# AdaLN attention block: the softmax sums reach the token rows by 32x32 turns on VectorE instead of copies and transposes on ScalarE and TensorE

## The chip, the cores and the metric

One Trainium2 chip, all 8 cores. Each core works on two of the sixteen sequences by itself; the cores exchange nothing. The metric is the device time of the slowest core in microseconds (us). Engine names in the profile: PE is TensorE's matmul, PEld its weight load, DVE is VectorE, ACT is ScalarE, POOL is GpSimd, SP is SyncE, which issues the DMAs. Li in a row is line i of the kernel before.

## The reference

The input is 16 sequences of 512 tokens by 256 channels, in float32. `mod` is six rows of 256 per sequence, made from a small condition vector.

```python
h = layernorm(x) * (1 + ca) + sa
q, k, v = split(h @ in_proj.T)              # 16 heads of 16 channels
attn = softmax(causal(q @ k.T / 4))         # over 512 keys
x = x + ga * ((attn @ v) @ out_proj.T)
h = layernorm(x) * (1 + cb) + sb
h_prev = h shifted by one token
r = sigmoid((mu_r*h + (1-mu_r)*h_prev) @ W_r.T)
k = (mu_k*h + (1-mu_k)*h_prev) @ W_k.T
x = x + gb * r * (square(relu(k)) @ W_v.T)
```

The layer norms run over the 256 channels. ga and gb are gates whose absolute value is at least 0.25.

## The kernel before

A core has two sequences (b = 0, 1), each cut into two halves of 256 queries (j = 0, 1). These four are the stages s = 2b + j of the attention. An odd stage attends to 512 keys, an even one to 256. The second half of the network, after the output projection, runs over five chunks c: stages 0, 1 and 2 are a chunk each, and stage 3 is two chunks of 128 tokens (c = 3, 4).

All five engines follow one list of steps written out by hand, the string `SCHEDULE`. An engine takes from it, in the order of the list, the steps that it has a function for, and each function waits on semaphores for what it needs. An engine never passes a step that waits. The steps that matter here:

- `max s u`: TensorE computes masked scores for the row maxima (L498, L510), and VectorE reduces them (L846 in even stages, L854 in odd ones). An odd stage has 16 of them. `max_t s` turns the maxima (L520), VectorE writes them (L861), and SyncE sends them by DMA into a row of `Qs` (L376). `score s 0 0` waits for that DMA.
- `proj b which j`: TensorE makes a projection (L473), ScalarE and VectorE split it in two pieces (L669, L836), and SyncE spreads the pieces by six DMAs into `Qs` and `Ks` (`stack`, L361 and L366). `max s 0` waits for them.
- `score s o v`: TensorE makes score blocks, transposed (L535), for one octet o of the 16 heads, ScalarE takes the exponential into `PT` (L683), and GpSimd zeroes the causal triangle in the first three of an octet (`mask`, L1005).
- `pv s o par`: TensorE multiplies the weights with the values (L555). The values carry sixteen columns of ones, so each head has 32 rows in the result: 16 channels, then its softmax sum. The bank holds four heads of a parity in 4 x 32 partitions, and 2 x 256 queries. ScalarE copies it to `oT` (L692).
- `head_t s t`: TensorE transposes `oT` with the identity (L564, four transposes), so that tokens lie on the partitions. VectorE takes the reciprocal of the sums (L868) and multiplies (L874).
- `attn_t c`: TensorE transposes the result back (L573), ScalarE copies it to `aT` (L706).
- `out_proj c`: TensorE multiplies `aT` with the gated projection (L581), VectorE adds x (L880).
- `stats2 c`, `norm2 c`, `xn2_t c`, `mix c`: second norm. VectorE makes the moments (L776, L780, L783), GpSimd the power -1/2 (L1012), VectorE normalizes (L794), TensorE transposes (L598), ScalarE scales (L716), VectorE makes the two mixtures (difference L322, then L907 four times, those of `key` first and those of `rec` last).
- `rec c`, `key c`, `value c`, `finish c`: the channel mix (L581, L608), with the output stored by DMA (L396).

All results of TensorE go through one ring of eight PSUM banks. `bank_plan` walks the list once and gives each step the bank, or the pair of adjacent banks for `max` and `score`, that was filled longest ago:

```python
first = min(firsts, key=lambda w: sorted(filled_at[w:w + count], reverse=True))
```

TensorE's step then waits until the engine that took the bank's former content is through with it. A `pv` step keeps its bank until `pv s o 1` is taken.

Of the kernel before, what the change touches and what calls it, by code (L numbers as in the profile page):

```python
# [71 lines left out]
max 3 14; score 2 0 2; max 3 15; head_t 1 0; out_proj 0; max_t 3; score 2 1 0; mask 2 0; score 2 1 1-2; mod_t 1;
head_t 1 1; pv 2 0 0-1; attn_t 1; mask 2 1; fold 1; score 3 0 0; stats2 0; score 3 0 1; pv 2 1 0-1; score 3 0 2;
mask 3 0; norm2 0; score 3 0 3-4; head_t 2 0; out_proj 1; head_t 2 1; score 3 0 5; stats2 1; score 3 0 6; score 3 1 0;
attn_t 2; xn2_t 0; score 3 1 1; pv 3 0 0-1; score 3 1 2-4; norm2 1; mask 3 1; mix 0; xn2_t 1; out_proj 2; stats2 2;
rec 0; score 3 1 5-6; key 0; mix 1; norm2 2; pv 3 1 0-1; xn2_t 2; value 0; head_t 3 0-1; finish 0; key 1; attn_t 3;
# [989 lines left out]
```

## Time and profile before

| what | us |
|---|---|
| median of three runs | 139.22 (138.80 to 139.79) |
| the profiled execution | 140.06 |
| its span on the slowest core (core 0) | 138.3 |
| spans of the other cores | 134.1 to 136.7 |

The span runs from the first to the last instruction of the core. The profiled execution's own time is 1.76 us more than its span, and 0.84 us more than the median of the runs. The granted TensorE clock of core 0 is 0.982 of full speed over the whole span.

### The profile page before, as it was taken

Reading aid. Unit: us, or ns where it says so; the run is one execution under the profiler, and the core shown is the slowest. Engines: PE = TensorE matmul, PEld = TensorE weight load, DVE = VectorE, ACT = ScalarE, POOL = GpSimd, SP = SyncE. Lnnn points to the kernel's source line nnn. Section 1 sums busy time; section 2 is a strip of 40 time slices with the busy share of each in tenths; the row PEclk is TensorE's granted clock in tenths of the full one; section 3 lists DMA queues with packets and bytes.
Section 4 is the critical chain, followed back from the end, with each engine's and each line's share of the span. In section 5 each row is a group of like instructions: output and inputs, shape, how many; then the busy total and the mean of one; then the engine's idle time right before and its main releaser. Section 6 shows DMA issues by size and latency. Waiting matters only on the chain.

```text
span 138.3 us, 3258 instructions; the slowest of 8 cores (134.1 to 138.3 us)
## 1 busy us (share of the span) xinstructions
PE 128.8 (93%) x1288; PEld 95.8 (69%) x1288; DVE 97.6 (71%) x187; ACT 80.1 (58%) x117; POOL 43.5 (31%) x74
## 2 busy tenths in 40 slices
PE   6799899988999989997999899999999999999990
PEld 2257788856676656865666667778778678888880
DVE  6645817796499999867889957717795454495962
ACT  6953465670239245199725934899899842606540
POOL 5593013654005411041420751499251300011000
PEclk9999998996899999999999999999999999999999
DMA  3896696940648100069005000000000000100104
GB/s 89 198 171 225 222 270 226 369 137 6 228 154 278 37 0 0 17 223 284 28 7 155 5 0 0 14 0 5 0 0 5 0 0 0 76 2 5 57 19 152
DMA packets 9726, 12.66 MB, mean 92 GB/s; under 512 B 872, under 2 KB 7408, under 8 KB 9584
## 3 DMA queue, kind: packets, MB, share of 16 engines
q1 hardware_dynamic: 9568, 12.46, 30.5%
q8 instruction: 10, 0.16, 0.5%
q14 instruction: 4, 0.03, 0.1%
q10 hardware_dynamic: 144, 0.00, 0.1%
HBM read 4.98 MB, written 1.05 MB: 44 GB/s over the span
## 4 chain that ended last, share of the span: by engine, by line
PE 70%; DVE 14%; DMA 10%; ACT 2%; issue 1%; POOL 1%; SPq 0%; DVEq 0%; ACTq 0%
PE ring L581 19%; PE ring L555 13%; PE ring L473 9%; DVE rmax L854 9%; PE ring L535 8%; PE ring L498 7%; PE ring L608 5%; DMA mod_sb<-mod_w 4%; DMA xin<-x 3%; DVE rmax L846 3%; DMA Ks<-post_area 2%; PE ring L564 2%; PE ring L510 2%; PE ring L573 2%; PE ring L598 1%
## 5 line engine op out<-in xcount | busy, mean ns | idle before, releaser
L683 ACT ACTIVATE PT<-ring 128x1024 f32<-128x1024 f32 x40 | 38.7, 1036 | 3.1 <-PE ring L535 2.8
L854 DVE TENSOR_REDUCE rmax<-ring 128x2 f32<-128x768 f32 (+1 forms) x32 | 32.6, 1084 | 4.2 <-PE ring L510 4.1
L1005 POOL TENSOR_SCALAR_AFFINE_SELECT PT<-PT 128x512 f32<-128x512 f32 (+1 forms) x24 | 19.0, 804 | 38.3 <-ACT PT L683 38.1
L498 PE MATMUL ring<-Ks,Qs 64*128 64x256 f32 (+3 forms) x128 | 21.1, 380 | 2.6 <-DVE rmax L846 1.0
L555 PE MATMUL ring<-PT,Va 128*32 128x256 f32 (+1 forms) x384 | 19.4, 346 | 0.1
L535 PE MATMUL ring<-Qs,Ks 64*128 64x256 f32 (+1 forms) x192 | 18.7, 304 | 0.5 <-ACT PT L683 0.2
L473 PE MATMUL ring<-hT,qk_sb 128*128 128x256 f32 x64 | 17.1, 420 | 0.2 <-ACT hT L649 0.2
L1012 POOL TENSOR_TENSOR rs<-nw,powers 128x2 f32<-128x2 f32 (+1 forms) x9 | 6.4, 714 | 34.3 <-DVE nw L783 34.3
L555 PEld LDWEIGHTS ring<-PT,Va 128*32 128x32 f32 x384 | 12.1, 110 | 6.3 <-ACT PT L683 1.0
L535 PEld LDWEIGHTS ring<-Qs,Ks 64*128 64x128 f32 x192 | 13.2, 186 | 4.0 <-issue 1.9
L846 DVE TENSOR_REDUCE rmax<-ring 128x6 f32<-128x768 f32 x16 | 14.6, 950 | 1.9 <-PE ring L510 1.8
L498 PEld LDWEIGHTS ring<-Ks,Qs 64*128 64x128 f32 x128 | 11.1, 188 | 6.9 <-issue 4.0
L473 PEld LDWEIGHTS ring<-hT,qk_sb 128*128 128x128 f32 x64 | 12.8, 206 | 2.9 <-ACT hT L649 0.7
L669 ACT ACTIVATE post_area<-ring 128x512 fp32r<-128x512 f32 x8 | 4.8, 595 | 14.0 <-PE ring L473 14.0
L510 PE MATMUL ring<-mask_k,mask_q 64*128 64x64 bf16 (+1 forms) x192 | 12.3, 205 | 0.0
L794 DVE TENSOR_SCALAR norm_area<-xin,mv,rs 128x256 f32<-128x256 f32 x12 | 6.3, 563 | 6.8 <-POOL rs L1012 6.8
L907 DVE SCALAR_TENSOR_TENSOR post_area<-post_area,small_sb,h 128x256 f32<-128x256 f32 (+1 forms) x20 | 7.7, 444 | 4.2 <-PE ring L581 2.1
L836 DVE TENSOR_TENSOR post_area<-ring,post_area 128x512 fp32r<-128x512 f32 x8 | 5.4, 686 | 6.7 <-ACT post_area L669 6.7
L692 ACT ACTIVATE oT<-ring 128x512 f32<-128x512 f32 x8 | 4.8, 600 | 8.4 <-PE ring L555 8.4
L510 PEld LDWEIGHTS ring<-mask_k,mask_q 64*128 64x128 bf16 x192 | 5.7, 95 | 4.5 <-issue 1.6
L421 PE MATMUL ring<-aT 128*128 128x512 bf16 x22 | 7.2, 476 | 1.3 <-DVE aT L932 1.3
L725 ACT ACTIVATE post_area<-ring 128x512 f32<-128x512 f32 (+1 forms) x5 | 2.6, 510 | 9.6 <-PE ring L608 9.6
(81 smaller groups left out, 184.9 us busy)
## 6 DMA issues: line engine op xcount, KB each, us to landing
Ks<-post_area SPq DMA_DIRECT2D x12, 256.0 KB, 2.9
Qs<-post_area SPq DMA_DIRECT2D x12, 256.0 KB, 2.9
xin<-x SPq DMA_DIRECT2D x4, 256.0 KB, 5.4
gated_w<-mod_w SPq DMA_DIRECT2D x1, 1024.0 KB, 7.5
late_sb<-late_w SPq DMA_DIRECT2D x4, 256.0 KB, 3.9
out<-post_area SPq DMA_DIRECT2D x3, 256.0 KB, 2.0
mod_sb<-mod_w SPq DMA_DIRECT2D x1, 512.0 KB, 5.8
gate_sb<-gate_rows SPq DMA_DIRECT2D x2, 256.0 KB, 3.6
```

Of the source, the lines that this page charges most:

```text
L421: mm(free_bank(("warm", k)), warm_b[:, 0:P], warm_b[:, :], start=True, stop=True)
L473: last = mm(bankt[:, i * JQ:(i + 1) * JQ], qk_sb[:, which, c, i * P:(i + 1) * P], hT[b][:, c, j * JQ:(j + 1) * JQ], start=(c == 0), stop=( ...
L498: mm(ring[:, banks[par], at:at + w], Qs[b][rows, n, q * P:(q + 1) * P], Ks[b][rows, n, 0:w], start=(at == 0), stop=False, skip_group_check ...
L510: last = mm(diagonal, mask_q[rows, half, :], masks, start=False, stop=True, skip_group_check=True)
L535: last = mm(ring[:, banks[par], at:at + n], Ks[b][rows, NP * o + hh, kb * P:(kb + 1) * P], Qs[b][rows, NP * o + hh, j * JQ + q0:j * JQ + q ...
L555: last = mm(OT[CT * hh:CT * (hh + 1), base + JQ - n:base + JQ], Va[b][:, kb, head_of(par, NP * o + hh), :], PT[:, pt_slot(s, o, v), par, a ...
L581: last = mm(bankt[:, t * E:(t + 1) * E], actT[:, c, t * P:(t + 1) * P], w[:, c, :], start=(c == 0), stop=(c == EC - 1))
L683: fn(PT[:, k % PT_PAIRS, :, :], pair(("score", s, o, v)), ACT.Exp, scale=SCALE).then_inc(taken["act"], 1)
L846: v.tensor_reduce(out=rmax[:, s, :, u:H:PAIRS].rearrange("p t a -> p a t"), in_=banks[:, :, 0:3 * P].rearrange("p a (t k) -> p a t k", t=3 ...
L854: v.tensor_reduce(out=rmax[:, s, qh, n:H:PAIRS], in_=banks[:, :, 0:(qh + 3) * P], axis=AX.X, op=ALU.max)\
L907: last = v.scalar_tensor_tensor(out=dst[:, e, cols], in0=dif[:, e, cols], scalar=mu_sb[:, which, e:e + 1], in1=h2[:, e, at:at + n], op0=AL ...
L1005: g_.affine_select(out=part, in_=part, compare_op=ALU.is_ge, fill=0.0, base=0, pattern=[[0, 2], [0, heads], [1, P]], channel_multiplier=-1 ...
```

## The change

VectorE has an instruction that transposes each 32 x 32 block of a tile in place of the whole. The result of `pv` has its heads in groups of exactly 32 partitions, so such a turn puts 32 tokens on the partitions of each group and the channels and the sum of a head side by side.

- `pv s o 1` is taken by VectorE: one turn of the 128 x 512 bank into `oT`. The wait for `pv_full` and the place in the list, which were ScalarE's, become VectorE's.
- `head_t` becomes `heads s o`, a step of VectorE alone: the reciprocal of 16 sums, the multiplication of 256 elements, and a turn of 128 x 256 back into `aT`. It follows each stage's two turns, one `heads` for each octet.
- `attn_t`, all TensorE transposes of these steps (eight `head_t` and five `attn_t`) and ScalarE's two kinds of copies are gone. The banks that these steps used are no longer claimed.
- `out_proj c` waits for VectorE's two turns back of its stage. For stages 1 to 3, the turn back waits until `out_proj` of the stage before has been filled.
- The channels now leave in their natural order, so the host no longer permutes the projection's rows.
- Apart from the dropped steps the order of the list is kept.

```diff
-score 1 0 0-1; pv 0 1 0-1; score 1 0 2; max 2 6; score 1 0 3; stack 1 0 1; head_t 0 0; score 1 0 4; max 2 7;
-score 1 0 5; head_t 0 1; score 1 0 6; max 3 0; ...
+score 1 0 0-1; pv 0 1 0-1; score 1 0 2; max 2 6; score 1 0 3; stack 1 0 1; heads 0 0; score 1 0 4; max 2 7; score 1 0 5;
+heads 0 1; score 1 0 6; max 3 0; ...
...
-            plan[opened] = plan[step] = (banks, fills, give(banks, "act"), freed)
+            plan[opened] = plan[step] = (banks, fills, give(banks, "dve"), freed)
...
-                wait_taken("attn_t", c)
+                pe.wait_ge(attn_ready, OCTETS * (CHUNKS[c][0] + 1))
...
-                fn(oT[:, o, :, :].rearrange("p a q -> p (a q)"), ring[:, PLAN[("pv", s, o, par)][0][0], :], ACT.Copy)\
-                    .then_inc(taken["act"], 1)
...
-                fn(aT[:, :, cols], bankt[:, 0:EC * n].rearrange("p (e q) -> p e q", e=EC), ACT.Copy).then_inc(took, 1)
...
+            def pv(s, o, par):
+
+                if par == 0:
+                    return
+                dve.wait_ge(pv_full, pv_index(s, o, par) + 1)
+                if s > 0:
+                    dve.wait_ge(attn_ready, OCTETS * (s - 1) + o + 1)
+                v.transpose(oT[:, o, :], ring[:, PLAN[("pv", s, o, par)][0][0], :]).then_inc(taken["dve"], 1)
+
+            def heads(s, o):
+
+                k = OCTETS * s + o + 1
+                dve.wait_ge(taken["dve"], PLAN[("pv", s, o, 1)][2][1])
+                turned = oT[:, o, :].rearrange("p (a i c) -> p a i c", a=2, c=CT)
+                v.reciprocal(rec_w[:, o, :, :], turned[:, :, :, D]).then_inc(rec_ready, 1)
+                if (s, o) == (0, 0):
+                    dve.wait_ge(filled, PLAN[("xn_t", B - 1, 0)][1])
+                dve.wait_ge(rec_ready, k)
+                v.tensor_tensor(attn[:, o, :].rearrange("p (i a d) -> p i a d", a=2, d=D), turned[:, :, :, 0:D],
+                                rec_w[:, o, :, :].unsqueeze(3).to_broadcast([P, 2, JQ // CT, D]), ALU.mult).then_inc(weighted, 1)
+                if s > 0:
+                    dve.wait_ge(filled, PLAN[("out_proj", s - 1)][1])
+                dve.wait_ge(weighted, k)
+                v.transpose(aT[:, o, :], attn[:, o, :]).then_inc(attn_ready, 1)
```

## Rows read from the trace of the kernel before

**Rows 1.** The page: busy time of each engine, and the chain by engine.

```profile
PE 128.8 (93%) x1288; PEld 95.8 (69%) x1288; DVE 97.6 (71%) x187; ACT 80.1 (58%) x117; POOL 43.5 (31%) x74
...
PE 70%; DVE 14%; DMA 10%; ACT 2%; issue 1%; POOL 1%; SPq 0%; DVEq 0%; ACTq 0%
```

**Rows 2.** Stretches: length; busy PE, PEld, DVE, ACT, POOL; clock, DMA share, GB/s.

```profile
41.00:54.00 13.00, 12.32 (x161) 8.27 (x159) 12.77 (x14) 7.46 (x9) 4.06 (x5) 1.00 0.30 97
...
72.00:78.00 6.00, 5.70 (x82) 3.61 (x80) 5.95 (x7) 3.96 (x6) 1.78 (x2) 1.00 0.36 94
...
90.00:98.00 8.00, 8.00 (x99) 6.38 (x94) 4.19 (x11) 7.34 (x10) 6.31 (x8) 1.00 0.01 2
```

**Rows 3.** Groups by line and shape: busy, mean ns, idle before.

```profile
L564 PE MATMUL ring<-ident,oT 128*128 128x128 f32 x32 | 4.8, 279 | 0.0
...
L573 PE MATMUL ring<-ident,norm_area 128*128 128x128 f32 x16 | 2.6, 283 | 0.0
...
L692 ACT ACTIVATE oT<-ring 128x512 f32<-128x512 f32 x8 | 4.8, 600 | 8.4 <-PE ring L555 8.4
...
L836 DVE TENSOR_TENSOR post_area<-ring,post_area 128x512 fp32r<-128x512 f32 x8 | 5.4, 686 | 6.7 <-ACT post_area L669 6.7
...
L874 DVE TENSOR_TENSOR norm_area<-ring,rec_w 128x256 f32<-128x256 f32 x8 | 3.4, 425 | 0.3
...
L868 DVE RECIPROCAL rec_w<-ring 128x16 f32<-128x16 f32 x8 | 2.0, 251 | 0.3 <-PE ring L564 0.2
```

**Rows 4.** The chain in order of time: start, length, what.

```profile
115.68 0.88 PE ring L564 x8
...
118.29 0.44 PE ring L573 x4
```

**Rows 5.** Timeline, 53 to 66 us: start, length, engine, line.

```profile
53.33 1.81 DVE L846 TENSOR_REDUCE rmax<-ring 128x6 f32<-128x768 f32 x2
...
55.20 0.49 PE L498 MATMUL ring<-Ks,Qs 64*128 64x128 f32 x4
...
55.75 1.99 PE L473 MATMUL ring<-hT,qk_sb 128*128 128x256 f32 x8
...
65.50 0.44 PE L498 MATMUL ring<-Ks,Qs 64*128 64x384 f32 x2 [0.86 <-DMA Ks<-post_area]
```

**Rows 6.** Timeline, 71 to 84 us.

```profile
71.15 10.22 DVE L854 TENSOR_REDUCE rmax<-ring 128x2 f32<-128x768 f32 x10 [0.62 <-PE ring L510]
...
75.13 5.87 ACT L683 ACTIVATE PT<-ring 128x1024 f32<-128x1024 f32 x6
...
75.28 0.50 PE L535 MATMUL ring<-Qs,Ks 64*128 64x256 f32 x4
...
79.90 3.23 PE L555 MATMUL ring<-PT,Va 128*32 128x256 f32 x64
```

**Rows 7.** Timeline, 87 to 92 us, and one stretch of 0.4 us.

```profile
87.25 0.41 DVE L861 SCALAR_TENSOR_TENSOR mT<-ring,mT 16x256 fp32r<-16x256 f32 x1
...
87.69 1.06 SPq L376 DMA_DIRECT2D Qs<-mT  x2
...
90.64 0.95 PE L535 MATMUL ring<-Qs,Ks 64*128 64x128 f32 x12
...
89.60:90.00 0.40, 0.40 (x16) 0.19 (x7) 0.37 (x2) 0.40 (x1) 0.40 (x1) 1.00 0.09 26
```

**Rows 8.** Timeline, 99 to 112 us.

```profile
99.38 3.23 PE L555 MATMUL ring<-PT,Va 128*32 128x256 f32 x64
...
99.85 1.51 DVE L794 TENSOR_SCALAR norm_area<-xin,mv,rs 128x256 f32<-128x256 f32 x2 [0.89 <-POOL rs L1012]
...
102.27 2.05 DVE L907 SCALAR_TENSOR_TENSOR post_area<-post_area,small_sb,h 128x256 f32<-128x256 f32 x4
...
105.68 1.89 PE L581 MATMUL ring<-late_sb,post_area 128*128 128x256 f32 x8
...
111.79 0.73 DVE L794 TENSOR_SCALAR norm_area<-xin,mv,rs 128x256 f32<-128x256 f32 x2
```

More of the change, by code:

```diff
@@ L72 @@
[L72 to L76, printed above, removed]
@@ L77 @@
-mix 2; attn_t 4; rec 1; out_proj 3; stats2 3; value 1; out_proj 4; norm2 3; stats2 4; norm2 4; mix 3; key 2; xn2_t 3;
-rec 2; finish 1; xn2_t 4; mix 4; value 2; key 3; rec 3; key 4; value 3; finish 2; rec 4; finish 3; value 4; finish 4
+score 1 0 0-1; pv 0 1 0-1; score 1 0 2; max 2 6; score 1 0 3; stack 1 0 1; heads 0 0; score 1 0 4; max 2 7; score 1 0 5;
+heads 0 1; score 1 0 6; max 3 0; stack 1 1 1; score 1 1 0; max 3 1; score 1 1 1; load 12; max 3 2-3; score 1 1 2;
+max_t 2; pv 1 0 0; max 3 4-7; pv 1 0 1; score 1 1 3; max 3 8; score 1 1 4; gate_load; max 3 9; fold 0; score 1 1 5;
@@ new lines @@
+max 3 10; score 1 1 6; max 3 11; score 2 0 0; max 3 12-13; score 2 0 1; pv 1 1 0-1; max 3 14; score 2 0 2; max 3 15;
+heads 1 0; out_proj 0; max_t 3; score 2 1 0; mask 2 0; score 2 1 1-2; mod_t 1; heads 1 1; pv 2 0 0-1; mask 2 1; fold 1;
+score 3 0 0; stats2 0; score 3 0 1; pv 2 1 0-1; score 3 0 2; mask 3 0; norm2 0; score 3 0 3-4; heads 2 0; out_proj 1;
+heads 2 1; score 3 0 5; stats2 1; score 3 0 6; score 3 1 0; xn2_t 0; score 3 1 1; pv 3 0 0-1; score 3 1 2-4; norm2 1;
+mask 3 1; mix 0; xn2_t 1; out_proj 2; stats2 2; rec 0; score 3 1 5-6; key 0; mix 1; norm2 2; pv 3 1 0-1; xn2_t 2;
@@ L79 @@
+value 0; heads 3 0-1; finish 0; key 1; mix 2; rec 1; out_proj 3; stats2 3; value 1; out_proj 4; norm2 3; stats2 4;
+norm2 4; mix 3; key 2; xn2_t 3; rec 2; finish 1; xn2_t 4; mix 4; value 2; key 3; rec 3; key 4; value 3; finish 2; rec 4;
+finish 3; value 4; finish 4
 """
@@ L95 @@
 TAKEN_BY = {"mod": "dve", "mod_t": "dve", "gate": "act", "xn_t": "act", "proj": "dve", "values": "act", "max": "dve",
-            "max_t": "dve", "score": "act", "head_t": "dve", "attn_t": "act", "out_proj": "dve", "xn2_t": "act", "key": "act",
+            "max_t": "dve", "score": "act", "out_proj": "dve", "xn2_t": "act", "key": "act",
             "rec": "act", "value": "dve"}
@@ L759, in _ @@
             run({"silu": silu, "xn_t": xn_t, "gate": gate,
-                 "values": values, "proj": proj, "fill": fill, "max_t": max_t, "score": score, "pv": pv,
-                 "attn_t": attn_t, "xn2_t": xn2_t, "key": key, "rec": rec, "norm1": norm1, "norm2": norm2})
+                 "values": values, "proj": proj, "fill": fill, "max_t": max_t, "score": score,
+                 "xn2_t": xn2_t, "key": key, "rec": rec, "norm1": norm1, "norm2": norm2})
         @block.vector
```

55 lines of the change are left out of this document (8 added, 47 removed).

## The prediction

> **What bounds the kernel now.** I read the page first [rows 1]. TensorE is busy for 93% of the span and makes up 70% of the chain that ended last, so TensorE work that goes away looks like time gained. VectorE has 14% of that chain and 71% of the span. An average hides the stages, so the table of stretches came next [rows 2]. From 41 to 54 us VectorE is busy for 12.77 of 13.00 us, and from 72 to 78 us for 5.95 of 6.00: these are the reductions of the two odd stages, and there VectorE is the bound or shares it. From 90 to 98 us TensorE has no gap and ScalarE is at 7.34 of 8.00; VectorE has room (4.19). The reader is to see two kinds of stretch: those where VectorE has no room and gets more work, and those where TensorE and ScalarE have none and get less. The groups by shape gave the prices [rows 3], the chain in order of time what a removed group costs on the path [rows 4], and timelines of four places who waits for whom [rows 5 to 8]. The granted clock is 1.00 in every stretch shown, so TensorE runs at 2.4 GHz there.
>
> **What is removed.** 48 transposes of TensorE: 32 of L564 and 16 of L573 [rows 3]. Their mean of 280 ns is mostly latency that overlaps. In the chain, eight take 0.88 us and four 0.44 [rows 4], so a group of four costs 0.44 us where TensorE is the bound, 5.3 us for all twelve groups' worth. Two groups (head_t 0 0 and 0 1) lie ahead of the wait of 0.86 us for a DMA at 65.50 [rows 5], and attn_t 0 lies ahead of a wait for VectorE's reductions. Nine groups or 4.0 us are left on the path. ScalarE loses eight copies of 0.60 us [rows 3] and five copies into aT of about the same length.
>
> **What is added.** Per stage, VectorE gets two turns of 128x512 out of PSUM and two of 128x256 within SBUF. The trace has no such instruction. The nearest row is L836, which reads 128x512 from the ring and takes 686 ns; for 256 elements it is L874 with 425 ns [rows 3]. The two differ by 0.26 us for 256 elements, so 512 elements can't go below 0.52 us at that rate, my lower bound. The upper bound is the slowest that VectorE shows per element: the pair at 99.85 took 1.51 us for 2 x 256 elements [rows 8]. I take 0.69 and 0.42, as all VectorE rows of these sizes that run alone lie there. The reciprocal (0.25) and the multiplication (0.42) stay, so VectorE gains 4 x 2 x 1.11 = 8.9 us, and a whole heads step takes about 0.25 + 0.42 + 0.42 plus two handovers of 0.03: 1.15 us.
>
> **Term 1, the turn of pv 0 0: +0.6.** It stands behind max 1 15 and ahead of max 2 0 in VectorE's list. VectorE comes out of its full stretch at 53.33 and reduces max 2 0 and 2 1 until 55.14 [rows 5]. The matmul of max 2 4 needs the banks of max 2 1 and starts at 55.20, the projection behind it at 55.75. A turn in front of these reductions moves both by up to 0.69, less an overlap of 0.08 between successive VectorE instructions. The projection feeds ScalarE, then six DMAs, for the last of which TensorE waits at 65.50. So the delay arrives in full; what TensorE saves by head_t 0 0 and 0 1 only makes that wait longer. ScalarE's saved copy isn't on this way.
>
> **Term 2, the turn of pv 1 0: +1.0.** VectorE reduces without a gap from 71.15 for 10.22 us [rows 6]. The turn comes after max 3 7, whose reduction ends about four of these steps later, at 75.3, so the bank of pv 1 0 is free at 75.9. Score 1 1 4, which now starts at 75.28, takes that bank (it was ScalarE's copy that freed it before). That is 0.7 late. The ring then matters: as attn_t 0 no longer claims a bank, the max and score steps behind it change pairs, and following the rule of the longest ago filled, max 3 10 comes to wait for the exponential of score 1 1 4 instead of a reduction. Exponentials take 0.98 (5.87 for 6), reductions 1.02, and by this alternation pv 1 1 starts at 80.9 instead of 79.90. The bounds are 0.6 (VectorE's own delay) and 1.5.
>
> **Term 3, from pv 1 1 to score 3 0 0: -0.2.** Three groups are gone here (head_t 1 0, 1 1, attn_t 1), 1.3 us of TensorE. But score 3 0 0 needs the maxima by DMA. VectorE writes them at 87.25, SyncE issues at 87.69, the data move until 90.0, and TensorE starts at 90.64 [rows 7]: a slack of 0.6. VectorE now has the turn of pv 1 1 (0.69) ahead of max 3 14 and the turn back in heads 1 0 (0.42) ahead of the maxima. VectorE waited for TensorE ahead of max 3 14 and ahead of out_proj 0, so I estimate that of 1.1 us about 0.4 arrives. The maxima land at 90.4 on the old scale, and TensorE, which would be there at 89.3, waits for them. Of 1.3 us, 0.2 to 0.3 is kept.
>
> **Term 4, from score 3 0 0 to the end of pv 3 0: -0.7.** TensorE needs 8.7 us from 90.64 to 99.38 [rows 7, 8] and loses three groups (1.3); ScalarE is the other bound there and loses four copies, of which two (attn_t 1 and pv 2 1) lie between the exponentials. pv 3 0 waits for the exponential of score 3 0 6, so ScalarE sets it: 0.7 us earlier. norm2 0 is covered: it waits for GpSimd's fold, and xn2_t 0 comes later.
>
> **Term 5, the turn of pv 3 0: +1.0.** Behind it on VectorE stand norm2 1 and mix 0. They ran beside pv 3 0, from 99.85 on, and ended at 104.32, with rec 0 at 105.7 [rows 8]. Now VectorE stands still until pv 3 0 ends (t0 = 102.6 on the old scale), turns until t0 + 0.75, normalizes in 0.73, takes 0.7 for the difference (a row of 512) and 2.05 for the four mixtures: rec 0 can start at t0 + 4.3 instead of t0 + 3.2. For the norm I took the row at 111.79, 0.73 for two, and not the one at 99.85, 1.51 for two: GpSimd ran a mask beside that one and nothing beside the other [rows 8], and at t0 + 0.75 GpSimd waits for the next exponential. With 1.51 the term is 1.8.
> The Trainium skill, SBUF — State Buffer, section "Who interferes with whom", has the rule behind these two rows: a VectorE instruction in a two-port mode and a GpSimd instruction take one port pair in turns, the later one blocked to the end of the earlier. By that rule the pair of norms would pay the 1.8 if a mask starts first; the trace agrees with the rule in the two rows.
>
> **Term 6, the tail: -1.2.** head_t 3 (0.88) and attn_t 3 and 4 (0.44) are on the chain [rows 4]. Behind pv 3 1 TensorE has xn2_t 2, value 0, key 1 and rec 1, some 5.8 us (a group of eight as at 105.68 is about 1.75), before out_proj 3. VectorE's value 0 and the two heads steps end 5.2 after pv 3 1, so they are hidden, with 0.6 to spare. Without that cover they would cost 2.9.
>
> **The sum.** 0.6 + 1.0 - 0.2 - 0.7 + 1.0 - 1.2 = +0.5. Against the profiled execution, 140.06, that is 140.6. It lies 0.84 above the median of the runs, so for the median I say 139.22 + 0.5 = 139.7.
>
> **The rivals.**
> A. TensorE's stream decides everywhere and VectorE's extra work is hidden. For it: 93% and 70% [rows 1], VectorE at 71%. Against it: 12.77 of 13.00 and 5.95 of 6.00 [rows 2], and an engine that takes its list in order. In full it gives 139.2 - 4.0 = 135.2; halfway (terms 2 and 5 don't come) 137.7. Chance 0.22.
> The Trainium skill, VectorE: DVE Perf Modes, section "The three transpose paths", speaks for A: it has 390 ns for a 128x128 bf16 transpose on TensorE and 311 ns for VectorE's 32x32 blocks, and its rules call the latter the fastest for blocks. No run here shows either figure.
> B. The other side: a turn costs more than a row of its size, as every 32 columns must be collected before one leaves. Place: the four turns of 512 in terms 1, 2, 3 and 5, each ahead of something late, and one turn back in term 3. At 1.4 us for 512 and 0.8 for 256 they add 0.7 four times and 0.4, and 0.3 in the tail: +3.5, or 143.2. It decides from about 0.9 us for 512, where the sum passes 1.4. For it: nothing in the trace says what a turn costs. Against it: rows of quite different operations have the same 0.69 and 0.42. Chance 0.2.
> C. The turn costs what I take, but waits are dearer: the ring in term 2 costs 1.5, the norm in term 5 pays for GpSimd, and a clock that falls in the new waits isn't needed for it. +0.5 + 0.5 + 0.8 = +1.8, or 141.0. Chance 0.12.
> That the change doesn't do what it says can be left out: by the diff no TensorE transpose of these steps stays.
>
> **How the numbers follow.** My forecast, 138.2 to 140.6, has 0.46. Two runs of this kernel can tell about 1% (1.4 us) from no change; the bounds are 137.8 and 140.6. Faster is A, 0.22; same is 0.46; slower is B and C, 0.32. The range goes to the half of A, 137.4, and into B up to a turn of about 1.2 us, 142.4; the far parts of A and B stay outside with some 0.1 each.
>
> **What would show each step.** Turns of about 0.7 and 0.42 us (B if above 0.9). A wait of about 1.5 us for the DMA ahead of max 3 0, at 66.1 instead of 65.5. pv 1 1 starting 1.6 after the old 79.9. A wait of TensorE for a DMA ahead of score 3 0 0 with SyncE's issue as the cause. A gap of TensorE ahead of xn2_t 1 and rec 0, with VectorE's L794 and mixture as releasers. No gap ahead of out_proj 3. If max 3 0 and pv 1 1 come on time, terms 1 and 2 were wrong and A gains.

## The result and the profile after

The changed kernel takes 141.66 us (median of 4 runs, 141.24 to 142.54), where the kernel before took 139.5 in the same session. The ratio is 1.0204 with a 95% interval of 1.0125 to 1.0282, so it is slower, by 1.3 to 2.8%. The forecast was 139.7 with a range of 137.4 to 142.4: the range held, the likeliest value was 2 us too low. The ratios of this document leave out executions in which one die ran slower as a whole, while the medians count all.

The profiled execution of the changed kernel took 141.24 us, with a span of 139.4 on its slowest core. First its page, the lines that answer to [rows 1], with the line of the granted clock in 40 slices.

```profile
PE 125.8 (90%) x1240; PEld 91.2 (65%) x1240; DVE 105.3 (76%) x203; ACT 74.3 (53%) x104; POOL 43.2 (31%) x74
...
PEclk9999999995999999999569999999999999999999
...
PE 53%; DVE 27%; DMA 11%; issue 3%; ACT 3%; POOL 1%; SPq 0%; ACTq 0%; DVEq 0%
```

TensorE lost 3.0 us of work, VectorE gained 7.7, and VectorE's share of the chain went from 14% to 27%. The line of the clock has a 5 and a 6 in the middle (the 5 further left, at some 31 us, lies ahead of the edit's first step, and the kernel before has such a dip there as well). The table of stretches on the same core (core 5) says where (length; busy PE, PEld, DVE, ACT, POOL; granted clock, DMA share, GB/s).

```profile
64.00:66.00 2.00, 1.18 (x16) 1.12 (x16) 1.49 (x3) 0.98 (x3) 0.00 (x0) 0.89 0.42 130
66.00:68.00 2.00, 2.00 (x19) 1.42 (x17) 1.68 (x3) 1.77 (x2) 0.92 (x1) 0.50 0.00 0
68.00:70.00 2.00, 2.00 (x20) 1.12 (x22) 1.88 (x2) 1.27 (x3) 0.81 (x2) 0.50 0.04 8
70.00:72.00 2.00, 2.00 (x27) 0.85 (x22) 0.41 (x1) 0.28 (x2) 0.64 (x1) 0.50 0.00 0
72.00:74.00 2.00, 1.75 (x30) 0.96 (x22) 0.93 (x2) 0.00 (x0) 0.00 (x0) 0.91 0.19 31
74.00:83.00 9.00, 8.05 (x118) 5.20 (x122) 9.00 (x11) 5.61 (x6) 3.52 (x3) 1.00 0.28 57
...
91.00:99.00 8.00, 7.04 (x104) 5.26 (x98) 6.47 (x14) 6.36 (x8) 7.44 (x9) 1.00 0.02 6
```

From 66 to 72 us the granted clock is 0.50, TensorE's lower level of 1.2 GHz. "Busy" is 2.00 of 2.00 there, because everything takes longer, not because more is done. The same place in the kernel before (core 0, its slowest), in its table of stretches:

```profile
66.00:70.00 4.00, 3.97 (x57) 2.52 (x59) 3.95 (x4) 3.20 (x4) 1.85 (x3) 1.00 0.04 13
```

57 matmuls in 4 us there, 39 in the changed kernel's four. From 91 to 99 us the mark of a shift of load is to be seen against [rows 2]: VectorE 6.47 of 8.00 instead of 4.19, and TensorE no longer without a gap.

The groups by shape, which answer to [rows 3]: busy, mean ns, idle before. The turns out of PSUM take 708 ns, the turns back 445.

```profile
L837 DVE STREAM_TRANSPOSE oT<-ring 128x512 f32<-128x512 f32 x8 | 5.7, 708 | 6.4 <-PE ring L555 6.4
...
L848 DVE TENSOR_TENSOR norm_area<-oT,rec_w 128x256 f32<-128x256 f32 x8 | 4.2, 520 | 0.3
L853 DVE STREAM_TRANSPOSE aT<-norm_area 128x256 f32<-128x256 f32 x8 | 3.6, 445 | 0.7
```

The timeline of TensorE and VectorE from 52 to 66 us, which answers to [rows 5]: the turn of pv 0 0 ahead of the reductions, and the wait ahead of max 3 0, now 2.05 us.

```profile
52.05 0.70 DVE L837 STREAM_TRANSPOSE oT<-ring 128x512 f32<-128x512 f32 x1
...
55.07 1.99 PE L473 MATMUL ring<-hT,qk_sb 128*128 128x256 f32 x8
...
64.83 0.45 PE L498 MATMUL ring<-Ks,Qs 64*128 64x384 f32 x2 [2.05 <-DMA Ks<-post_area]
```

From 69 to 83 us, which answers to [rows 6]:

```profile
69.42 3.15 PE L555 MATMUL ring<-PT,Va 128*32 128x256 f32 x32
...
73.07 4.08 DVE L820 TENSOR_REDUCE rmax<-ring 128x2 f32<-128x768 f32 x4 [2.27 <-PE ring L510]
...
77.07 0.70 DVE L837 STREAM_TRANSPOSE oT<-ring 128x512 f32<-128x512 f32 x1
...
77.20 0.50 PE L535 MATMUL ring<-Qs,Ks 64*128 64x256 f32 x4 [0.23 <-DVE rmax L820]
...
82.23 3.23 PE L555 MATMUL ring<-PT,Va 128*32 128x256 f32 x64
```

32 matmuls take 3.15 us at the lower clock; the 64 of pv 1 1 take 3.23 at the higher. VectorE, full in this stretch before, now waits 2.27 us for TensorE at 73.07. And score 1 1 4, at 77.20, waits for a reduction and not for the turn ahead of it.

From 89 to 93 us, which answers to [rows 7]: the maxima, their DMA, and a wait of 0.96 us of TensorE.

```profile
89.88 0.39 DVE L827 SCALAR_TENSOR_TENSOR mT<-ring,mT 16x256 fp32r<-16x256 f32 x1
...
90.30 1.08 SPq L376 DMA_DIRECT2D Qs<-mT  x2
...
92.96 0.95 PE L535 MATMUL ring<-Qs,Ks 64*128 64x128 f32 x12 [0.96 <-DMA Qs<-mT]
```

From 100 to 109 us, which answers to [rows 8]: VectorE waits for pv 3 0, turns, normalizes, mixes, and rec 0 waits for it.

```profile
100.85 3.23 PE L555 MATMUL ring<-PT,Va 128*32 128x256 f32 x64 [0.42 <-ACT PT L666]
...
104.14 0.72 DVE L837 STREAM_TRANSPOSE oT<-ring 128x512 f32<-128x512 f32 x1 [2.01 <-PE ring L555]
...
104.78 0.69 DVE L760 TENSOR_SCALAR norm_area<-xin,mv,rs 128x256 f32<-128x256 f32 x2
...
106.19 1.84 DVE L885 SCALAR_TENSOR_TENSOR post_area<-post_area,small_sb,h 128x256 f32<-128x256 f32 x4
...
108.17 1.96 PE L564 MATMUL ring<-late_sb,post_area 128*128 128x256 f32 x8 [0.48 <-DVE post_area L885]
```

One core is not enough here. The cores reach max_t 1 at times 3 to 4 us apart (50.2 to 54.0 us in the kernel before, 49.7 to 52.8 in the changed one), as their loads come in, and that hides a change of 1 us in the span. So all comparisons below are lengths between landmarks that the timeline of each of the eight cores shows: the starts of max_t 1, max 3 0, max_t 3, score 3 0 0 and rec 0, and the end of TensorE's last matmul. The median of the eight cores, in us, with the smallest and largest total:

```
                  max_t 1 to  max 3 0 to  max_t 3 to  score 3 0 0  rec 0 to   total, least to most
                  max 3 0     max_t 3     score 3 0 0 to rec 0     the end
before            11.30       20.87       4.27        15.04        29.23      80.7  80.6 to 80.9
changed           11.89       23.18       4.56        15.22        28.06      82.95 81.6 to 83.5
e1_filled         12.17       20.97       4.56        15.22        28.06      80.97 80.95 to 81.0
e2_before_moved   11.30       25.58       4.51        15.41        29.23      86.0  83.1 to 87.2
e3_turn00         11.28       22.35       4.31        15.22        28.06      81.2  80.2 to 82.9
e4_turn30         11.91       23.23       4.55        14.65        28.09      82.45 81.2 to 82.9
e5_score_first    11.89       22.86       4.57        15.22        28.10      82.6  82.15 to 83.3
e6_three_moves    11.29       22.34       3.95        15.05        28.09      80.7  79.9 to 82.6
e7_turn10_twice   11.84       21.57       4.54        15.22        28.06      81.3  81.2 to 84.1
e8_half_filled    11.66       20.96       4.58        15.22        28.20      80.6  80.5 to 80.7
e9_turns_placed   11.09       21.33       3.97        15.05        28.72      80.2  79.5 to 81.1
e10_six_again     11.81       20.97       4.57        15.22        28.81      81.5  80.5 to 82.3
e11_late_moves    11.71       20.97       3.97        15.04        29.36      81.1  79.8 to 82.0
```

The second column is where the time went: 2.31 us in the changed kernel's median core, 1.0 to 2.7 on the single ones. On all eight cores TensorE waits 1.80 to 2.08 us ahead of max 3 0, and on all eight the granted clock then is 0.50 for some 3 to 7 us: on cores 0, 2 and 7 it falls in the wait itself, on the others 0.6 to 2 us behind max 3 0. In the kernel before the wait is 0.61 to 0.86 us and the clock stays at 1.00 on all eight. The other columns together are 0.11 us shorter than before (0.59 + 0.29 + 0.18 - 1.17).

### The profile page after: what moved, and what is told of

Same layout as the page of the kernel before. It is cut to its first block, busy times and chain, and to the rows that moved or that the text cites. A ratio compares the mean times of both kernels' runs of the same rounds, so it can differ in the third digit from the quotient of the medians.

```text
span 139.4 us, 3156 instructions; the slowest of 8 cores (134.9 to 139.4 us)
## 1 busy us (share of the span) xinstructions
PE 125.8 (90%) x1240; PEld 91.2 (65%) x1240; DVE 105.3 (76%) x203; ACT 74.3 (53%) x104; POOL 43.2 (31%) x74
## 4 chain that ended last, share of the span: by engine, by line
PE 53%; DVE 27%; DMA 11%; issue 3%; ACT 3%; POOL 1%; SPq 0%; ACTq 0%; DVEq 0%
DVE rmax L820 16%; PE ring L564 15%; PE ring L555 11%; PE ring L473 9%; PE ring L591 5%; PE ring L498 5%; PE ring L535 5%; DVE rmax L812 4%; DMA mod_sb<-mod_w 4%; DMA xin<-x 3%; DMA Ks<-post_area 2%; ACT PT L666 2%; DMA Qs<-mT 1%; DVE oT L837 1%; DVE post_area L885 1%
## 5 line engine op out<-in xcount | busy, mean ns | idle before, releaser
L498 PE MATMUL ring<-Ks,Qs 64*128 64x256 f32 (+3 forms) x128 | 22.2, 395 | 5.0 <-DMA Ks<-post_area 2.0
L555 PE MATMUL ring<-PT,Va 128*32 128x256 f32 (+1 forms) x384 | 20.8, 364 | 0.6 <-ACT PT L666 0.4
L498 PEld LDWEIGHTS ring<-Ks,Qs 64*128 64x128 f32 x128 | 11.6, 193 | 10.3 <-issue 6.2
L535 PEld LDWEIGHTS ring<-Qs,Ks 64*128 64x128 f32 x192 | 13.7, 192 | 4.7 <-issue 1.7
L473 PE MATMUL ring<-hT,qk_sb 128*128 128x256 f32 x64 | 16.6, 410 | 0.2 <-ACT hT L632 0.2
L837 DVE STREAM_TRANSPOSE oT<-ring 128x512 f32<-128x512 f32 x8 | 5.7, 708 | 6.4 <-PE ring L555 6.4
L564 PE MATMUL ring<-late_sb,post_area 128*128 128x256 f32 x32 | 7.8, 382 | 0.5 <-DVE post_area L885 0.5
L671 ACT ACTIVATE Ks<-kpat 128x1024 fp32r<-128x1024 f32 x8 | 8.0, 1044 | 0.0
```

What stands on the lines that cost most here:

```text
L473: last = mm(bankt[:, i * JQ:(i + 1) * JQ], qk_sb[:, which, c, i * P:(i + 1) * P], hT[b][:, c, j * JQ:(j + 1) * JQ], start=(c == 0), stop=( ...
L498: mm(ring[:, banks[par], at:at + w], Qs[b][rows, n, q * P:(q + 1) * P], Ks[b][rows, n, 0:w], start=(at == 0), stop=False, skip_group_check ...
L535: last = mm(ring[:, banks[par], at:at + n], Ks[b][rows, NP * o + hh, kb * P:(kb + 1) * P], Qs[b][rows, NP * o + hh, j * JQ + q0:j * JQ + q ...
L555: last = mm(OT[CT * hh:CT * (hh + 1), base + JQ - n:base + JQ], Va[b][:, kb, head_of(par, NP * o + hh), :], PT[:, pt_slot(s, o, v), par, a ...
L564: last = mm(bankt[:, t * E:(t + 1) * E], actT[:, c, t * P:(t + 1) * P], w[:, c, :], start=(c == 0), stop=(c == EC - 1))
L671: fn(Ks[b][:, 2 * part:2 * part + 2, :], kpat[:, :].unsqueeze(2).to_broadcast([P, 2, T]), ACT.Copy)\
```

## The experiments

My theory was then: without the clock, the terms of the prediction sum to about nothing; the longer wait ahead of max 3 0 brings TensorE to its lower clock, and that is the 2%. The rival: VectorE's stream behind max 3 0 is the loss, through the turn of pv 1 0 and the ring (term 2), and the clock only follows.

**e1_filled: work in the wait.** Spare matmuls into the bank that max 3 0 claims, ahead of its wait for the DMA.

```diff
+                if (s, u) == (3, 0):
+                    for _ in range(FILLERS):
+                        mm(ring[:, banks[0], 0:2 * P], mask_q[:, 0, :], mask_q[:, :, :].rearrange("p a q -> p (a q)"),
+                           start=True, stop=True)
+FILLERS = 14
```

> The changed kernel with one thing more: in the wait of TensorE ahead of max 3 0, after the banks are free and before the wait for the six DMAs, it makes 14 matmuls of 128x256 bf16 (two mask tiles, already in place) into the bank that max 3 0 overwrites. Nothing else moves. Theory 1, the clock: in the changed kernel TensorE stands still for 2.05 us at 62.8 and is granted half the clock from 66 to 72, which costs 2 to 2.6 us between max 3 0 and max 3 4 (7.67 us against 5.10 before). Then the granted clock stays at 1.00 here, that stretch is 5.1 to 5.4 us, and the time falls by 1.4 to 1.9% against the changed kernel, to within 0.5% of the kernel before. Theory 2, the longer way from max 3 0 to pv 1 1 comes from VectorE's queue and the ring: then the stretch stays above 7 us and the time within 0.4% of the changed kernel's, 1.02 of the kernel before.

The timeline and the table of stretches of core 0:

```profile
60.33 1.69 PE L497 MATMUL ring<-mask_q 128*128 128x256 bf16 x14 [0.51 <-ACT PT L675]
61.95 0.45 PE L507 MATMUL ring<-Ks,Qs 64*128 64x384 f32 x2
```

```profile
62.00:66.00 4.00, 3.96 (x55) 2.58 (x58) 3.49 (x4) 2.76 (x4) 1.68 (x2) 1.00 0.01 4
```

The clock stays at 1.00 behind max 3 0 on all eight cores and max 3 0 to max_t 3 takes 20.96 to 20.97 us on each, 0.1 more than before and 2.2 less than the changed kernel's median core. The fillers ran 0.28 us over. The four times, 137.45 to 151.16 us (median 139.73, 139.18 for before), lie too far apart for a ratio, so that the expected fall of 1.4 to 1.9% is not shown here but in e10_six_again. What the rival needs, a stretch that stays long at full clock, isn't there.

**e2_before_moved: the wait without the change.** The kernel before, with head_t 0 0 and 0 1 moved behind max 3 0, so that TensorE has less to do ahead of the same DMA.

```diff
-stack 1 0 1; head_t 0 0; score 1 0 4; max 2 7; score 1 0 5; head_t 0 1; score 1 0 6; max 3 0; stack 1 1 1; score 1 1 0;
-max 3 1; score 1 1 1; load 12;
+stack 1 0 1; score 1 0 4; max 2 7; score 1 0 5; score 1 0 6; max 3 0; stack 1 1 1; head_t 0 0; score 1 1 0;
+max 3 1; score 1 1 1; head_t 0 1; load 12;
```

> The kernel before, with the same work, but head_t 0 0 and head_t 0 1 moved behind max 3 0 and score 1 1 1, so that TensorE has 0.9 us less to do ahead of its wait for the six DMAs. No VectorE turn is in it. Theory 1, the clock: the wait grows from 0.86 to 1.7 us or more and the granted clock falls to half for some 6 us behind it, so max 3 0 to max 3 4 takes 7 us or more (5.10 before) and the time rises by 1 to 1.8%. Theory 2, the clock falls for another cause (more load of VectorE or of the chip): it stays at 1.00 and the time within 0.5%.

It took 145.71 us, ratio 1.0486 (1.0346 to 1.0627), where a rise of 1 to 1.8% was expected. Core 1, timeline and stretches:

```profile
65.34 0.44 PE L498 MATMUL ring<-Ks,Qs 64*128 64x384 f32 x2 [1.62 <-ACT PT L683]
```

```profile
66.00:70.00 4.00, 4.00 (x34) 2.77 (x32) 3.20 (x6) 2.05 (x2) 1.62 (x2) 0.60 0.02 4
70.00:74.00 4.00, 4.00 (x42) 1.99 (x40) 2.65 (x4) 1.28 (x2) 0.75 (x2) 0.54 0.00 0
```

The waits were 1.62 to 1.73 us and the clock fell on six of eight cores (cores 0 and 5 kept it), for 3 to 10 us. So no turn of VectorE is needed: a thinner stream ahead of that DMA does it to the old kernel too. How long it stays low and which cores are hit differs from core to core. The two cores that kept the clock are still 2.4 us slower than before (83.1 against 80.7), which is the price of the two moved groups and their banks, not of the clock. That price was not expected; the clock accounts for the other 2.9 us of the median core (86.0 against 83.1).

**e3_turn00: term 1 alone.** The turn of pv 0 0 becomes a step of its own, behind proj 1 0 1 in VectorE's list.

```diff
-pv 0 0 1; load 10; score 0 1 2; max 2 0-1; max_t 1; max 2 2-4; proj 1 0 1; max 2 5;
+pv 0 0 1; load 10; score 0 1 2; max 2 0-1; max_t 1; max 2 2-4; proj 1 0 1; turn 0 0; max 2 5;
```

> The changed kernel with the turn of pv 0 0 as a step of its own, moved from ahead of max 2 0 to behind proj 1 0 1 on VectorE; nothing else of the list moves, though the ring shifts as the bank is held longer. Theory 1 (term 1 of the prediction): the way from the reductions' start to max 3 0 is 0.6 us shorter, 24.2 instead of 24.8. TensorE then waits 1.3 to 1.6 us for the DMAs instead of 2.05; if the clock falls for the length of that wait it may stay up, and the time falls by 2 to 2.3%; if it falls all the same, by 0.4%. Rival: max 3 0 comes as late as before the move, as the DMAs are bound by something else, and the time is the same within 0.3%.

Max_t 1 to max 3 0 went from 11.89 back to 11.28 us: term 1 is 0.61, as forecast. The time was 141.06, ratio 1.0159 (1.0073 to 1.0246), as the clock still fell on six cores. Core 5 kept it, behind a wait of 1.53, and shows a price that was not expected (its timeline, and its table of stretches with the clock at 1.00):

```profile
61.13 0.44 PE L502 MATMUL ring<-Ks,Qs 64*128 64x384 f32 x2 [1.53 <-ACT PT L670]
...
71.55 0.50 PE L539 MATMUL ring<-Qs,Ks 64*128 64x256 f32 x4 [0.84 <-DVE oT L840]
```

```profile
62.00:66.00 4.00, 3.96 (x59) 2.38 (x60) 4.00 (x5) 3.22 (x4) 2.21 (x3) 1.00 0.02 4
```

The later turn holds its bank longer, the ring gives other banks to the steps behind it, and score 1 1 4 now comes to the bank of pv 1 0 and waits 0.84 us for that turn. On the two cores at full clock max 3 0 to max_t 3 is 21.4 us instead of 20.97.

**e4_turn30: term 5 alone.** The turn of pv 3 0 behind mix 0.

```diff
-pv 3 0 0-1; score 3 1 2-4; norm2 1; mask 3 1; mix 0; xn2_t 1;
+pv 3 0 0-1; score 3 1 2-4; norm2 1; mask 3 1; mix 0; turn 3 0; xn2_t 1;
```

> The changed kernel with the turn of pv 3 0 as a step of its own, moved on VectorE behind mix 0, so that norm2 1 and mix 0 no longer stand behind the end of pv 3 0. Theory 1 (term 5): the way from the start of pv 3 0 to rec 0 goes back from 7.3 to 6.3 us, and the time falls by 1.0 us or 0.7%. Rival: rec 0 or the ring is bound by ScalarE there, and the way stays at 7 us or more, the time within 0.3%.

Score 3 0 0 to rec 0 fell from 15.22 to 14.65 us, by 0.57 of the 1.0 that I expected. The ratio was 1.0138 (1.0041 to 1.0234). VectorE's timeline on core 0 has the reason:

```profile
100.18 1.73 DVE L764 TENSOR_SCALAR norm_area<-xin,mv,rs 128x256 f32<-128x256 f32 x2 [0.89 <-POOL rs L993]
...
102.63 2.05 DVE L888 SCALAR_TENSOR_TENSOR post_area<-post_area,small_sb,h 128x256 f32<-128x256 f32 x4
```

Earlier, the norms fall beside GpSimd's masks (two, from 100.03 for 1.74 us) and take 1.73 us for two, where they take 0.69 in the changed kernel. The wait that was taken away came back as a slower instruction.

**e5_score_first: useful work in the wait.**

```diff
-score 1 0 6; max 3 0; stack 1 1 1; score 1 1 0; max 3 1; score 1 1 1; load 12;
+score 1 0 6; score 1 1 0; score 1 1 1; max 3 0; stack 1 1 1; max 3 1; load 12;
```

> The changed kernel with one move in its list: score 1 1 0 and score 1 1 1 stand ahead of max 3 0, where they stood behind it. Their operands are long there, so they fill the wait of 1.80 to 2.08 us for the stacked Ks with work that is due anyway, as the 14 spare matmuls of e1_filled did with work that is not. Theory (the granted clock falls after that wait, and only there): the wait left ahead of max 3 0 is under 1.1 us, the granted clock stays 1.00 on all eight cores behind it, max 3 0 to max_t 3 together takes 20.0 to 21.0 us where the changed kernel's median core has 22.7, and the time is 138.6 to 140.0, ratio to before 0.995 to 1.005. Rival (the loss there is VectorE's stream, the turn of pv 1 0 and its bank, and the clock only follows it): the stretch stays at 22 us or more and the time at 141 or more. Rival 2 (ScalarE can't take the two scores early, so TensorE waits for banks instead): idle time of over 0.8 us that ends on ScalarE stands ahead of score 1 1 1 or max 3 0.

My theory in this form fell. The time was 141.62 us, ratio 1.0156 (1.0043 to 1.0268), and max 3 0 to max_t 3 took 22.86: the numbers that the rival had named. But the rival has the clock only follow a loss of VectorE's, and e1_filled has all of VectorE's turns with 20.97. Core 1, timeline and stretches:

```profile
62.56 0.97 PE L535 MATMUL ring<-Qs,Ks 64*128 64x128 f32 x12 [0.41 <-ACT PT L666]
64.00 0.44 PE L498 MATMUL ring<-Ks,Qs 64*128 64x384 f32 x2 [0.46 <-DMA Ks<-post_area]
...
65.31 0.46 PE L498 MATMUL ring<-Ks,Qs 64*128 64x384 f32 x2 [0.34 <-ACT PT L666]
```

```profile
64.00:68.00 4.00, 3.33 (x30) 1.99 (x30) 3.74 (x5) 2.39 (x4) 1.68 (x2) 0.70 0.10 32
```

The long wait is gone (the longest on any core is 0.54 us), and yet the clock fell on all eight cores, 0.5 to 3 us behind max 3 0. On six of them waits of 0.3 to 0.4 us behind max 3 0, where the borrowed scores are missing, come on top of the two ahead of it. So it doesn't take one long wait. Idle time alone doesn't tell either. On core 2 the clock fell 0.5 us behind max 3 0, after waits of 0.41 and 0.47 us ahead of it. Core 1 of e10_six_again (below) kept it after 0.50 and 0.77. First core 2 of this run, then that core, timeline and stretch:

```profile
63.74 0.45 PE L498 MATMUL ring<-Ks,Qs 64*128 64x384 f32 x2 [0.47 <-DMA Ks<-post_area]
...
64.00:68.00 4.00, 3.80 (x34) 2.04 (x36) 3.73 (x5) 2.39 (x4) 1.68 (x2) 0.54 0.01 4
```

```profile
65.06 0.44 PE L507 MATMUL ring<-Ks,Qs 64*128 64x384 f32 x2 [0.77 <-DMA Ks<-post_area]
...
64.00:68.00 4.00, 3.19 (x43) 2.15 (x41) 3.43 (x7) 3.07 (x4) 0.82 (x1) 1.00 0.36 95
```

What runs between the waits differs too: scores of 64 rows in fp32 here, spare matmuls of 128 rows in bf16 there. No run separates the kind of work from the place of the gaps.

**e6_three_moves: e5 with two turns and one heads step moved.**

```diff
-max 2 2-4; proj 1 0 1; max 2 5;
+max 2 2-4; proj 1 0 1; turn 0 0; max 2 5;
...
-heads 1 0; out_proj 0; max_t 3; score 2 1 0;
+out_proj 0; max_t 3; heads 1 0; score 2 1 0;
...
-mask 3 1; mix 0; xn2_t 1;
+mask 3 1; mix 0; turn 3 0; xn2_t 1;
```

> e5_score_first with three more moves: the turn of pv 0 0 stands behind proj 1 0 1 (as in e3_turn00), the turn of pv 3 0 behind mix 0 (as in e4_turn30), and heads 1 0 behind out_proj 0 and max_t 3 instead of ahead of them on VectorE. If the terms add as each was measured without the clock: term 1 gives back 0.6 us, term 5 gives back 0.57, the move of heads 1 0 brings the m vector's transfer forward by some 0.4, and the bank that the late turn of pv 0 0 holds costs up to 0.8 at score 1 1 4. The sum is 0.8 to 1.8 us under e5_score_first, so 137.3 to 139.0 us, ratio to before 0.984 to 0.999. Rival (the stretch is bound by VectorE's sum, not by where the turns stand): each move only shifts the wait, and the time is within 0.4 us of e5_score_first.

It took 140.59 us, ratio 1.0059 (0.9964 to 1.0154). That is about 1.3 us under e5_score_first by the ratios, whose intervals overlap, and 1.9 by the median totals (80.7 against 82.6), so the moves do add. The 137.3 to 139.0 us that were expected didn't come, as the clock still fell on four cores. Max_t 3 to score 3 0 0 went from 4.57 to 3.95, by 0.6: heads 1 0 had held up the maxima, and with them their DMA. Term 1 came back in full (11.29), the idle time of 0.84 at score 1 1 4 stands on all eight cores, and on the four cores that kept the clock the total is 79.9 to 80.0, under the 80.7 of before.

**e7_turn10_twice: term 2 doubled, with the clock kept.** 11 fillers, and the turn of pv 1 0 run twice.

```diff
+                if (s, o) == (1, 0):
+                    dve.wait_ge(attn_ready, OCTETS)
+                    v.transpose(attn[:, :, :].rearrange("p o q -> p (o q)"), ring[:, PLAN[("pv", s, o, par)][0][0], :])
+FILLERS = 11
```

> The changed kernel with 11 spare matmuls in the wait ahead of max 3 0 (so the clock stays) and one more turn of pv 1 0, 128 x 512 from the same bank into the sums' scratch, ahead of the real one: the suspected cost of term 2 doubled, 0.71 us more on VectorE at that place. If VectorE's stream sets the pace there and the whole turn lands on the path, max 3 0 to max_t 3 is 0.6 to 0.75 us longer than in e1_filled (20.97 us), so 21.6 to 21.7. If the turn mostly falls into VectorE's own gaps, as the 0.43 us measured for term 2 instead of 1.0 suggests, it is 0.1 to 0.4 longer. If the bank is what costs (score 1 1 4 waits for the turn's end), the wait ahead of score 1 1 4 grows by 0.7 whichever way.

The timeline of core 4:

```profile
73.25 0.71 DVE L848 STREAM_TRANSPOSE norm_area<-ring 128x512 f32<-128x512 f32 x1
...
73.88 0.67 DVE L849 STREAM_TRANSPOSE oT<-ring 128x512 f32<-128x512 f32 x1
...
74.61 0.51 PE L507 MATMUL ring<-Ks,Qs 64*128 64x512 f32 x2 [0.71 <-DVE oT L849]
```

On the cores at full clock the stretch is 21.56 to 21.57 us, 0.60 more than 20.97: VectorE sets the pace there, and nearly the whole 0.67 of one more turn lands on the path (successive VectorE instructions overlap by 0.08). The step that waits is max 3 9, not score 1 1 4. On three cores the clock fell 2.3 to 2.5 us behind this wait, 13 us behind max 3 0, and those took 2.8 us longer. So the clock fell behind a wait of 0.7 us in this place on three cores of eight, and behind 0.61 to 0.86 ahead of max 3 0 in the kernel before on none.

**e8_half_filled and e10_six_again: how much filling is enough, and its time.** Both are the changed kernel with `FILLERS = 6`.

> The changed kernel with 6 spare matmuls instead of the 14 of e1_filled: the wait of 1.80 to 2.08 us ahead of max 3 0 is cut in two idle parts, about 0.5 us ahead of them and 0.6 to 0.9 us behind. If only one unbroken wait of over 1.5 us brings the clock down, it stays at 1.00 on all eight cores and max 3 0 to max_t 3 takes 20.7 to 21.0 us. If idle time adds up over the place however it is broken, it falls on some cores and their stretch takes 22 us or more.

> The kernel of e8_half_filled again, timed: the change as it is, with only the clock kept up by 6 spare matmuls. Its stretches sum to 80.5 us from max_t 1 to the end where before has 80.7 and the changed kernel's median core 82.45. If the clock is what made the change slower, the ratio to before is 0.995 to 1.003, against 1.0204 for the change itself. If the change loses time that these stretches don't show (the start, or other places in some executions), it is 1.010 or more.

Core 2 of e8_half_filled, timeline and stretches:

```profile
59.81 0.82 PE L497 MATMUL ring<-mask_q 128*128 128x256 bf16 x6 [0.50 <-ACT PT L675]
60.92 0.45 PE L507 MATMUL ring<-Ks,Qs 64*128 64x384 f32 x2 [0.29 <-DMA Ks<-post_area]
```

```profile
61.00:65.00 4.00, 3.97 (x54) 2.63 (x58) 3.96 (x5) 3.27 (x4) 1.68 (x2) 1.00 0.04 14
```

Six fillers, 0.82 us of work, do: the clock stays at 1.00 on all eight cores, the stretch is 20.96 and the total 80.5 to 80.7, that of before. Timed in twelve runs, the same kernel has a ratio of 1.0011 (0.9977 to 1.0045). The whole loss of the change is gone once TensorE has something to do in that wait, though VectorE has all its turns. In the profiled execution of e10 the waits around the fillers were 0.50 and, on five cores, 0.38 to 0.77; there too the clock stayed.

**e9_turns_placed: the version that uses what was found.** Six fillers, the turn of pv 0 0 behind proj 1 0 1, of pv 1 0 behind max 3 8 (so that the ring gives score 1 1 4 another bank), of pv 3 0 behind mix 0, and heads 1 0 behind max_t 3. The other moves are written as in e6_three_moves.

```diff
-max 3 4-7; pv 1 0 1; score 1 1 3; max 3 8; score 1 1 4;
+max 3 4-7; pv 1 0 1; score 1 1 3; max 3 8; turn 1 0; score 1 1 4;
...
+FILLERS = 6
```

> The changed kernel with the 6 spare matmuls of e8_half_filled and four steps of VectorE moved in the list: the turn of pv 0 0 behind proj 1 0 1, the turn of pv 1 0 behind max 3 8 (so that score 1 1 4 gets a bank that waits for max 3 7 and not for that turn, which cost 0.84 us in e3_turn00 and e6_three_moves), the turn of pv 3 0 behind mix 0, and heads 1 0 behind out_proj 0 and max_t 3. Added from the stretches as they were measured one by one: 11.3 + 3.14 + 17.8 + 3.95 + 15.05 + 28.1 = 79.3 us from max_t 1 to the end, where before has 80.7 and e8_half_filled 80.5. If the stretches add and the clock stays, it is 1.2 to 1.5 us faster than before: ratio 0.989 to 0.992. Rival (the later turn of pv 1 0 is late at score 1 1 5 instead, by up to 0.8 us): ratio 0.995 to 0.999, and the wait stands ahead of score 1 1 5. Rival 2 (TensorE's stream is so thin behind the shorter wait that the clock falls all the same): the stretch behind max 3 0 is over 18.5 us and the ratio 1.00 or more.

It took 138.74 us (12 runs) against 139.59 for before (23 runs): ratio 0.9935, 0.9892 to 0.9979, and so beats the kernel before by a small, measurable amount, somewhat less than the 0.989 to 0.992 expected. Core 3, timeline:

```profile
74.30 0.71 DVE L849 STREAM_TRANSPOSE oT<-ring 128x512 f32<-128x512 f32 x1
...
75.06 0.50 PE L548 MATMUL ring<-Qs,Ks 64*128 64x256 f32 x4 [0.27 <-DVE oT L849]
...
88.98 0.95 PE L548 MATMUL ring<-Qs,Ks 64*128 64x128 f32 x12 [0.78 <-DMA Qs<-mT]
```

The wait of 0.84 for the turn is now 0.27, at score 1 1 5, where the rival had put up to 0.8. Four cores that ran at full clock have a total of 79.5 to 79.6, 1.15 us under before. The expected 79.3 nearly holds for them; on the other four the granted clock reads 0.81 for 10 to 12 us of the last column, which is up to 29.6 us long there. That doesn't come from the edit: e10_six_again and e11_late_moves, run beside it, have the same on some cores.

**e11_late_moves: e9 without its two early moves.**

> The changed kernel with the 6 spare matmuls, the turn of pv 3 0 behind mix 0 and heads 1 0 behind max_t 3, and the turns of pv 0 0 and pv 1 0 left where the change has them: e9_turns_placed without its two early moves. If the moves add: max_t 1 to max 3 0 11.66 us, max_t 3 to rec 0 19.0 (4.55 + 15.22 = 19.77 in the changed kernel), the sum from max_t 1 to the end 79.7. If the m vector's transfer doesn't come earlier for it, max_t 3 to score 3 0 0 stays at 4.55 instead of 3.95.

Its columns are 11.71, 20.97, 3.97 and 15.04, as expected; the total on its best core is 79.8, where e9 has 79.5. So the two late moves bring 0.8 us of the gain and the two early ones 0.3: of 0.6 from term 1, 0.25 to 0.4 goes back into the ring (21.2 to 21.4 instead of 20.97).

## Why the prediction was right and wrong

That the change wouldn't pay was right, and so was half of the reason: VectorE's turns, ahead of steps that others wait for, use up what TensorE saves. What made the kernel slower than before is a step that the sum put at nothing: the granted clock, which falls around the longer wait ahead of max 3 0. The range held by luck, as its upper part was there for a turn dearer than its row. By luck too rival C came nearest, with 141.0: it added up 1.5 us for the ring and norms slowed by GpSimd behind pv 3 0, and neither came.

- The price of a turn was right: 708 and 445 ns, forecast 690 and 420. Rival B (a turn dearer than its row) is out. That rates of quite different VectorE operations agree at a size was the better guide than the fear of an unknown instruction.
- Term 1, +0.6: +0.59, and -0.61 in e3_turn00. Right, with the chain that it named. (With six fillers the same stretch is 11.66 and 11.81 us, +0.4 and +0.5; no run shows why.)
- Term 2, +1.0: from max 3 0 to the start of pv 1 1 it is 14.41 before and 14.83 with the clock kept, so +0.42. The step that failed is "that bank is taken by score 1 1 4": in the changed kernel's ring score 1 1 4 comes to a bank that a reduction frees, as the row at 77.20 shows, and the turn's bank goes to max 3 9. Nor does max 3 10 wait for the exponential of score 1 1 4: it takes the pair of max 3 8, which a reduction frees, as before. The mechanism exists, as e3_turn00 showed with 0.84 us, but not in this order. Following the ring was good for the idea and not for the bank. That VectorE sets the pace was right: e7_turn10_twice put 0.60 of one more turn on the path.
- Term 3, -0.2: -0.03 (10.73 to 10.70 us, e8_half_filled). The wait for the DMA ahead of score 3 0 0 came as named, with 0.96 us. The step "about 0.4 of 1.1 arrives" was too low: with heads 1 0 behind max_t 3 the same stretch is 10.10 us (e11_late_moves), so that step alone had cost 0.6.
- Term 4, -0.7: -0.85 (8.74 to 7.89).
- Term 5, +1.0: +1.03 (6.30 to 7.33), with the norm at 0.69 for two, as chosen. What it would give to undo it was mis-stated, as e4_turn30 showed.
- Term 6, -1.2: -1.17. No gap stands ahead of out_proj 3.

Without the clock these sum to 0.59 + 0.42 - 0.03 - 0.85 + 1.03 - 1.17 = 0.0, where I had +0.5. The measured +2.2 us is the term that the sum hadn't. (The forecast lay 2.0 us low: 1.7 by the change, and 0.3 because the kernel before took 139.5 beside it, not the 139.22 that I had started from.) I had looked at the granted clock, found 1.00 in every stretch, and taken it for given; in rival C I wrote that "a clock that falls in the new waits isn't needed for it". The same sum said that the wait ahead of max 3 0 would grow by what TensorE saves ahead of it and what VectorE adds, to about 1.5 us, and I took that for harmless idle time. It grew to 1.80 to 2.08 us, and the clock cost 0.9 to 2.6 us per core (e1_filled's 20.97 against 21.88 to 23.55). This is shown from both sides: with work in the wait the loss is gone (e1_filled, e8_half_filled, e10_six_again at 1.0011), and with a longer wait the kernel before loses as well (e2_before_moved). The median of the runs, 141.66, lies 2.2 above 139.5, as the median of the totals does (82.95 - 80.7).

What isn't settled: what exactly decides whether the clock falls. In e3_turn00 two cores with a wait of 1.53 us kept it and six with 1.56 to 1.74 lost it; in e2_before_moved the two that kept it had 1.72, and one with 1.62 lost it; in e5_score_first it fell on all eight with no wait above 0.54; in e7_turn10_twice it fell on three behind one of 0.7; in e10_six_again it stayed on a core with 0.50 and 0.77 around 0.8 us of matmuls. The runs show that it isn't the longest wait, nor idle time alone, and no more. Whether the fillers help by filling or by being another kind of matmul is open.

Where the gain of 4.0 us on TensorE's path went, then: 1.2 of it arrived at the tail and 0.85 between score 3 0 0 and pv 3 0, the rest is wait (for the DMA ahead of max 3 0, VectorE's reductions, the maxima's DMA, the mixture), and the first of these waits cost more than it saved.

## What to carry to other kernels

When an edit takes work from TensorE ahead of a wait that a DMA or another engine ends, price the longer wait by the granted clock behind it, on every core, and not only by its own length: here six spare matmuls in the gap took the ratio from 1.020 to 1.001, while real work pulled into it from just behind left it at 1.016. That work left gaps where it came from and is of another kind than the fillers; which of the two made the difference isn't shown. And in an engine that takes its list in order, new work belongs behind the steps that others wait for; with four steps of VectorE's list placed so, and the fillers, the ratio was 0.9935.
